# Embedding gathers released by a count of finished matmul products, with one pause for the gram rounds in place of two

## The chip, the cores and the metric

The kernel runs on one core of one Trainium2 chip. The metric is the device time of one call in microseconds (us), with the gathers, the loads of the weights and the store of the result inside it. Times before: a median of 211.72 us over 3 runs (211.63 to 213.06).

## The reference

A small recommender network: 26 embedding lookups for each of 512 samples, the inner products of all pairs of embeddings, and one dense layer over everything.

```python
sparse_embed = emb_tables[field_idx[None, :], x_sparse]     # 512 x 26 x 64, gathered
z = sparse_embed.reshape(B, N_FIELDS * K)                   # 512 x 1664
gram = jnp.einsum('bik,bjk->bij', sparse_embed, sparse_embed)
iu, ju = jnp.triu_indices(N_FIELDS, k=1)
inner = gram[:, iu, ju]                                     # 512 x 325
dnn_in = jnp.concatenate([x_dense, z, inner], axis=-1)      # 512 x 2002
h = jax.nn.relu(dnn_in @ w1 + b1)                           # 2002 x 2002
out = jax.nn.sigmoid(h @ w2 + b2)                           # 512 x 1
```

All is in float32.

## The kernel before

**Tiling.** The batch is four tiles of 128 samples (bt 0 to 3). The 2002 inputs are laid out on 16 row tiles of up to 128: 13 hold the embeddings (two tiles for each group of four fields, one for the last two fields), three hold inner products, dense features and the bias. The 2002 columns of w1 go in two halves, h 0 and h 1. So there are 64 pieces of weights (phase, row tile, half), of 128 x about 1000 numbers, each loaded by SyncE's queue (line 779, 500 KB) into one of five buffers (`RAW`). Each piece is used for two batch tiles in each phase: tiles 0 and 1 in phase A, tiles 2 and 3 in phases B1 (half 1) and B2 (half 0).

**Products.** To keep float32 accuracy, weights and inputs are split in a high and a low part. ScalarE writes `w_hi` (line 848), VectorE `w_lo` = `w_raw` - `w_hi` in two halves (line 930); ScalarE writes `x_hi` (line 874), VectorE `x_lo` (line 960). A *product* is one piece times one batch tile: six matmuls on TensorE, two each of w_hi by x_hi (line 1080), w_lo by x_hi (line 1083) and w_hi by x_lo (line 1086), accumulated in PSUM. There are 128 products, here named p0 to p127 in the order in which TensorE runs them; a name as t11.h0.b0 is row tile 11, half 0, batch tile 0. The last product of an accumulation stands on lines 1070 to 1072.

**Gathers.** GpSimd issues 104 indirect DMAs (line 824), each of 128 rows of 64 numbers into `E`. Two or four of them make an *arrival*, one group of fields for one batch tile. There are 28 arrivals: 0 to 13 for batch tiles 0 and 1, 14 to 27 for tiles 2 and 3. When an arrival has landed, VectorE transposes it to `T` (line 947); then `x_hi` and `x_lo` are made from `T`, and `ET` copies (lines 879 and 965) for the grams. `E` has five places (`ER`), so arrival k waits for the transpose of arrival k-5 (semaphore `turned`).

**Pacing.** From the fifth gather on, each gather is followed by a fill of a small tile, `pace` (line 832), and GpSimd waits for the fill before it goes on. The fills are counted by the semaphore `paced`; loads 4 to 7 of the weights wait for counts of it (`gate_of`), so that they do not all go at once. `HELD_BACK` holds the gathers of arrival 16 until two rounds of grams are done (`gram_done`), and those of arrival 17 until four are.

**Grams.** The inner products come out of eight rounds of small matmuls on TensorE (line 1040), four for batch tiles 0 and 1 (in the middle of the program, among p43 to p50) and four for tiles 2 and 3 (behind p102). They are copied out by ScalarE and VectorE (lines 892 and 978), and come back through DMAs as the inputs of the last three row tiles.

**Order.** The order of the instructions of TensorE, ScalarE, VectorE and SyncE is written by a planner in the program, `make_orders`. It walks through the products in a given list and puts work on each engine by fixed costs, among them a cost per gather: 1.25 us for the first two arrivals and 1.50 behind them. Each engine then runs its list in order; an instruction whose operand is late holds up everything behind it on its engine.

Of the kernel before, what the change touches and what calls it, by code (L numbers as in the profile page):

```python
# [8 lines left out]
F32 = mybir.dt.float32  # L9
# [4 lines left out]
P = 128  # L14
# [46 lines left out]
ER = 5  # L61
PACE = 64
WARM = 25
# [8 lines left out]
LOOK = 0.5  # L72
HELD_BACK = {16: 2, 17: 4}
SOON = 4
GROUPS = P // 4
PER_BANK = 8
# [104 lines left out]
def gate_of(m):  # L181

    return SOON + 1 + 2 * (m - BEHIND)

# [7 lines left out]

INNER_KEYS = [IN_KEY + m for m in range(IT)]

# [3 lines left out]
HOP = 0.08  # L199
# [16 lines left out]
def make_orders():  # L216
# [37 lines left out]
    next_hi = 0  # L254
    e_landed, g_issued = [], []
    pe_done = {}
# [10 lines left out]
    def gather():  # L267

        nonlocal pool_at
        while len(e_landed) < len(ARRIVALS):  # L270
            k = len(e_landed)
            if k >= ER:
                if ("turn", k - ER) not in done:
                    return
                pool_at = max(pool_at, done["turn", k - ER] + HOP)
            if k in HELD_BACK:
                if ("gram", HELD_BACK[k] - 1) not in done:
                    return
                pool_at = max(pool_at, done["gram", HELD_BACK[k] - 1] + HOP)
            for _ in range(GROUP_GATHERS[ARRIVALS[k][1]]):  # L280
                pool_at += 1.25 if k < 2 else 1.50
                g_issued.append(pool_at)
            e_landed.append(pool_at + LAND[min(k, len(LAND) - 1)])
# [24 lines left out]
    def update():  # L308
# [3 lines left out]
        while len(w_landed) < len(pieces):  # L312
            m = len(w_landed)
            if m < EARLY:
                load(m, 1.2)
            else:
                at = 0.0
                if m < BEHIND:
                    at = e_landed[1]
                elif m < GATED:  # L320
                    if gate_of(m) >= len(g_issued):
                        break
                    at = g_issued[gate_of(m)]
                if m >= RAW:
                    if ("lo", m - RAW, 1) not in done:
                        break
                    at = max(at, done["lo", m - RAW, 1] + HOP)
                load(m, max(at, w_landed[-1] - 2.0))
# [168 lines left out]
    while left or ready["act"] or ready["dve"]:  # L497
        engine = min(clock, key=lambda e: clock[e])
        others = min(clock[e] for e in clock if e != engine)
        if engine == "pe":  # L500
# [17 lines left out]
            if best[0] == "product":  # L518
                done[("p",) + best] = end
            else:  # L520
                done["gram", best[1]] = end
# [91 lines left out]
def build(nc, dense_t, idx, base, emb, w1, w2, b2, out, gram_dram):  # L613
    with ExitStack() as ctx:
# [10 lines left out]
        ones = sb("ones", [P, P], F32)  # L625
        pace = sb("pace", [P, PACE], F32)
        warm = sb("warm", [P, 1], F32)
# [29 lines left out]
        ones_ready = sem("ones_ready")  # L657
        paced = sem("paced")
        table_ready = sem("table_ready")
# [105 lines left out]
        def _(sp):  # L765
            sp.dma_start(x_idx[:, 0:SOON], idx[:, 0:SOON]).then_inc(first_idx_landed, 16)
            sp.dma_start(x_idx[:, SOON:N_GATHERS], idx[:, SOON:N_GATHERS]).then_inc(idx_landed, 16)
            for op in SP_OPS:
                if op[0] == "load":
                    m = op[1]  # L770
                    ph, t, h = PIECES[USED[m]]
                    if EARLY <= m < BEHIND:
                        sp.wait_ge(e_landed[1], 16 * GROUP_GATHERS[ARRIVALS[1][1]])
                    elif BEHIND <= m < GATED:
                        sp.wait_ge(paced, gate_of(m) - SOON + 1)
                    if m >= RAW:
                        sp.wait_ge(w_split, 2 * (m - RAW + 1))

                    sp.dma_start(w_raw[:, m % RAW, 0:HALF_W[h]], w1[t, :, HALF_AT[h]:HALF_AT[h] + HALF_W[h]])\
                      .then_inc(w_landed[m % RAW], 16)  # L780
# [32 lines left out]
        def _(pool):  # L813
# [4 lines left out]
            for k, (bt, g) in enumerate(ARRIVALS):  # L818
                if k >= ER:
                    pool.wait_ge(turned, k - ER + 1)  # L820
                if k in HELD_BACK:
                    pool.wait_ge(gram_done, HELD_BACK[k])
                for j in range(GROUP_GATHERS[g]):
                    nc.gpsimd.indirect_dma_start(  # L824
                        out=E[:, k % ER, j, :], out_offset=None, in_=emb_rows,
                        in_offset=bass.IndirectOffsetOnAxis(ap=row_idx[:, at:at + 1], axis=0))\
                      .then_inc(e_landed[k % ER], 16)
                    at += 1
                    if at == SOON:
                        pool.wait_ge(idx_ready, 2)  # L830
                    if at > SOON:
                        nc.gpsimd.memset(pace[:], 0.0).then_inc(paced, 1)  # L832
                        pool.wait_ge(paced, at - SOON)

# [174 lines left out]
        def _(pe):  # L1009
# [6 lines left out]
            for step in PE_OPS:  # L1016
# [27 lines left out]
                if step[0] == "product":  # L1044
# [20 lines left out]
                    if end:  # L1065

                        pe.wait_ge(x_split, x_lo_count(*key_of(step)))
                        for q in (0, 1):
                            pe.wait_ge(w_split, 2 * RANK[n] + q + 1)
                            nc.tensor.matmul(acc[q], xh, hi[:, cols[q]], start=first, stop=False)  # L1070
                            nc.tensor.matmul(acc[q], xh, lo[:, cols[q]], start=False, stop=False)  # L1071
                            last = nc.tensor.matmul(acc[q], xl, hi[:, cols[q]], start=False, stop=True)  # L1072
                            if q == 0:
                                last.then_inc(half_done, 1)
                    else:
# [9 lines left out]
                        for q in (0, 1):  # L1085
                            last = nc.tensor.matmul(acc[q], xl, hi[:, cols[q]], start=False, stop=False)  # L1086
                    if k in RELEASE:
                        last.then_inc(piece_done, 1)
# [70 lines left out]
```

## Time and profile before

| what | value |
| --- | --- |
| median of 3 runs | 211.72 us |
| the profiled execution | 211.94 us, its span 209.7 us |
| busy: TensorE, its weight loads | 201.0, 162.2 us |
| busy: VectorE, ScalarE, GpSimd | 147.7, 129.6, 127.9 us |
| gathers | 104, of 1059 ns on average on GpSimd |
| fills | 100, of 167 ns on average |
| TensorE's granted clock | 0.997 of full speed on average |

The span reaches from the first to the last instruction of the profiled execution; the 2.24 us beside it lie before and after. Busy times of different engines overlap. TensorE's is a share of 96% of the span, GpSimd's 61%, and GpSimd's work ends with the last gather, at about three quarters of the span.

### The profile page before, as it was taken

Reading aid. Unit: us, or ns where it says so; the run is one execution under the profiler, and the core shown is the slowest. Engines: PE = TensorE matmul, PEld = TensorE weight load, DVE = VectorE, ACT = ScalarE, POOL = GpSimd, SP = SyncE. Lnnn points to the kernel's source line nnn. Section 1 sums busy time; section 2 is a strip of 40 time slices with the busy share of each in tenths; the row PEclk is TensorE's granted clock in tenths of the full one; section 3 lists DMA queues with packets and bytes.
Section 4 is the critical chain, followed back from the end, with each engine's and each line's share of the span. In section 5 each row is a group of like instructions: output and inputs, shape, how many; then the busy total and the mean of one; then the engine's idle time right before and its main releaser. Section 6 shows DMA issues by size and latency. Waiting matters only on the chain.

```text
span 209.7 us, 3900 instructions
## 1 busy us (share of the span) xinstructions
PE 201.0 (96%) x1340; PEld 162.2 (77%) x1340; DVE 147.7 (70%) x346; ACT 129.6 (62%) x257; POOL 127.9 (61%) x210
## 2 busy tenths in 40 slices
PE   8999999899989999999999799999999999999993
PEld 8966876678767887776887688888888888788882
DVE  3666664698917769879568899582987698673473
ACT  2774553497918939976475836784899957542201
POOL 4778888887878888758877878878784000000000
PEclk9999999999999999999999999999999999999998
DMA  5387999976673922336886566978597268023100
GB/s 155 96 297 235 323 336 379 327 213 226 163 272 103 279 79 32 116 76 170 259 296 210 135 213 203 317 223 304 155 311 221 87 193 296 9 45 54 33 0 0
DMA packets 15388, 39.00 MB, mean 186 GB/s; under 512 B 3881, under 2 KB 5281, under 8 KB 15369
## 3 DMA queue, kind: packets, MB, share of 16 engines
q1 hardware_dynamic: 11688, 35.27, 50.9%
q0 software_dynamic: 3328, 3.41, 8.0%
q8 instruction: 10, 0.16, 0.3%
q10 hardware_dynamic: 353, 0.08, 0.2%
q14 instruction: 9, 0.07, 0.1%
HBM read 37.71 MB, written 0.69 MB: 183 GB/s over the span
## 4 chain that ended last, share of the span: by engine, by line
PE 65%; POOL 15%; DMA 6%; DVE 5%; issue 5%; ACT 2%; DVEq 0%; POOLq 0%; ACTq 0%
PE slot L1080 19%; PE slot L1083 18%; PE slot L1086 18%; POOL E L824 13%; DMA E<-emb,row_idx 5%; PE slot L1040 4%; PE slot L1070 2%; PE slot L1071 2%; PE slot L1072 2%; DVE G L978 2%; POOL pace L832 2%; DVE w_lo L930 1%; ACT w_hi L848 1%; DMA x_idx<-idx 1%; DVE slot L1004 1%
## 5 line engine op out<-in xcount | busy, mean ns | idle before, releaser
L824 POOL DMA_INDIRECT E<-emb,row_idx x104 | 110.2, 1059 | 31.8 <-POOL pace L832 25.2
L930 DVE TENSOR_TENSOR w_lo<-w_raw,w_hi 128x500 fp32r<-128x500 f32 (+6 forms) x128 | 80.0, 671 | 10.2 <-ACT w_hi L848 9.4
L848 ACT CAST w_hi<-w_raw 128x1000 fp32r<-128x1000 f32 (+6 forms) x64 | 65.3, 1029 | 25.8 <-DMA w_raw<-w 16.9
L1080 PE MATMUL slot<-w_hi,x_hi 128*128 128x500 f32 (+5 forms) x236 | 75.0, 399 | 3.8 <-ACT x_hi L874 2.5
L1083 PE MATMUL slot<-w_lo,x_hi 128*128 128x500 f32 (+5 forms) x236 | 73.1, 390 | 0.0
L1086 PE MATMUL slot<-w_hi,x_lo 128*128 128x500 f32 (+5 forms) x236 | 72.8, 389 | 0.0
L1080 PEld LDWEIGHTS slot<-w_hi,x_hi 128*128 128x128 f32 (+2 forms) x236 | 43.1, 189 | 15.8 <-ACT x_hi L874 5.4
L1083 PEld LDWEIGHTS slot<-w_lo,x_hi 128*128 128x128 f32 (+2 forms) x236 | 44.5, 189 | 9.5 <-DVE w_lo L930 0.4
L1086 PEld LDWEIGHTS slot<-w_hi,x_lo 128*128 128x128 f32 (+2 forms) x236 | 44.5, 189 | 9.3 <-DVE x_lo L960 0.3
L879 ACT COPY ET<-T 32x128 f32<-32x128 f32 (+4 forms) x89 | 32.6, 366 | 2.0
L947 DVE STREAM_TRANSPOSE T<-E 128x256 f32<-128x256 f32 x24 | 10.6, 442 | 21.3 <-DMA E<-emb,row_idx 21.2
L874 ACT CAST x_hi<-T 128x256 fp32r<-128x256 f32 x24 | 9.7, 404 | 18.7 <-DVE T L947 18.6
L832 POOL MEMSET pace<- 128x64 f32 x100 | 16.7, 167 | 0.1
L978 DVE COPY G<-slot 26x208 f32<-26x208 f32 x32 | 11.8, 369 | 6.1 <-PE slot L1040 5.3
L965 DVE COPY ET<-T 32x128 f32<-32x128 f32 (+4 forms) x55 | 14.3, 259 | 1.7
L892 ACT COPY G<-slot 26x208 f32<-26x208 f32 x32 | 10.4, 324 | 8.1 <-PE slot L1040 7.4
L960 DVE TENSOR_TENSOR x_lo<-T,x_hi 128x256 fp32r<-128x256 f32 x24 | 10.1, 421 | 4.2 <-ACT x_hi L874 3.8
L1004 DVE SCALAR_TENSOR_TENSOR slot<-slot,w_all 128x500 f32<-128x500 f32 (+1 forms) x16 | 10.7, 696 | 2.2 <-PE slot L1072 2.0
L1040 PEld LDWEIGHTS slot<-ET 64*64 64x64 f32 x512 | 8.5, 135 | 3.4 <-issue 2.1
L1040 PE MATMUL slot<-ET 64*64 64x52 f32 x512 | 9.5, 221 | 0.4 <-DVE G L978 0.4
L1012 PE MATMUL slot<-ones 128*128 128x128 f32 x50 | 8.8, 360 | 1.0 <-POOL ones L814 1.0
L960 DVE TENSOR_TENSOR x_lo<-x_in,x_hi 117x128 fp32r<-117x128 f32 (+2 forms) x12 | 3.4, 291 | 8.8 <-ACT x_hi L866 8.8
(39 smaller groups left out, 80.0 us busy)
## 6 DMA issues: line engine op xcount, KB each, us to landing
w_raw<-w SPq DMA_DIRECT2D x32, 501.0 KB, 5.0
w_raw<-w SPq DMA_DIRECT2D x32, 500.0 KB, 4.8
E<-emb,row_idx POOLq DMA_INDIRECT x104, 4.0
w_all<-w SPq DMA_DIRECT2D x1, 1001.0 KB, 7.1
gram_dram<-G SPq DMA_DIRECT2D x8, 84.5 KB
x_in<-gram_dram SPq DMA_DIRECT2D x8, 42.0 KB
x_in<-G SPq DMA_DIRECT2D x4, 58.5 KB
x_in<-G SPq DMA_DIRECT2D x4, 19.5 KB
```

The lines of the kernel that those rows point to most:

```text
L824: nc.gpsimd.indirect_dma_start(out=E[:, k % ER, j, :], out_offset=None, in_=emb_rows, in_offset=bass.IndirectOffsetOnAxis(ap=row_idx[:, at ...
L832: nc.gpsimd.memset(pace[:], 0.0).then_inc(paced, 1)
L848: nc.scalar.copy(w_parts(m)[0], w_source(m)).then_inc(w_hi_ready, 1)
L879: nc.scalar.copy(*et_copy(bt, part, i, h, half)).then_inc(et_by_act, 1)
L930: nc.vector.tensor_tensor(lo[:, cols], w_source(m)[:, cols], hi[:, cols].bitcast(F32), ALU.subtract)\
L960: nc.vector.tensor_tensor(lo, src, hi.bitcast(F32), ALU.subtract).then_inc(x_split, 1)
L965: nc.vector.tensor_copy(*et_copy(bt, part, i, h, half)).then_inc(et_by_dve, 1)
L978: nc.vector.tensor_copy(gram_place(bt % 2, s, rnd), gram_view(bt, s, b)).then_inc(g_copied_dve, 1)
L1040: last = nc.tensor.matmul(slot[AUX[bt]][64 * c:64 * c + 64, at:at + 2 * FIELDS], e.rearrange("k s f -> k (s f)"), e[:, :, 0:FIELDS], start ...
L1080: nc.tensor.matmul(acc[q], xh, hi[:, cols[q]], start=first, stop=False)
L1083: nc.tensor.matmul(acc[q], xh, lo[:, cols[q]], start=False, stop=False)
L1086: last = nc.tensor.matmul(acc[q], xl, hi[:, cols[q]], start=False, stop=False)
```

## The change

The fills and their semaphore are gone. Each gather has a number in a list, `ALLOWED`, and waits until TensorE has finished so many products (semaphore `made`, raised by the fifth of a product's six matmuls). The number is that of the first product that uses the gather's arrival, less 12 (`LEAD`), and one more for each further gather of the arrival, never falling. The list begins with 13 gathers that wait for nothing, and goes on 1, 2, 3 for the next three, 4 to 7 for arrival 5, and so on to 36 to 39 for arrival 13; arrival 14 has 52 and 53, arrival 15 has 55 and 56, arrival 16 four times 56, arrival 17 has 56 to 59, and the last arrival has 91, 91, 92 and 93. Loads 4 to 7 wait for 1, 3, 5 and 7 products. The gathers of arrival 16 wait for four rounds of grams; arrival 17 has no pause of its own. The planner counts 1.18 us for a gather, whichever it is, and lets gathers and loads wait for products; with that it writes new orders for all engines.

```diff
-PACE = 64
-HELD_BACK = {16: 2, 17: 4}
+PAUSE, RESUME = 16, 4
 SOON = 4
+LEAD = 12
 def gate_of(m):
-    return SOON + 1 + 2 * (m - BEHIND)
+    return 1 + 2 * (m - BEHIND)
+def make_allowed():
+    products = [s for s in make_todo() if s[0] == "product"]
+    allowed = []
+    for bt, g in ARRIVALS:
+        first = next(n for n, s in enumerate(products) if key_of(s) == (bt, g))
+        for j in range(GROUP_GATHERS[g]):
+            allowed.append(max(first - LEAD + j, allowed[-1] if allowed else 0))
+    return allowed
...
@@ the planner's gather() @@
-            for _ in range(GROUP_GATHERS[ARRIVALS[k][1]]):
-                pool_at += 1.25 if k < 2 else 1.50
-                g_issued.append(pool_at)
+            while gathers < sum(GROUP_GATHERS[g] for _, g in ARRIVALS[:k + 1]):
+                count = ALLOWED[gathers]
+                if count > len(ticks):
+                    return
+                if count:
+                    pool_at = max(pool_at, ticks[count - 1] + HOP)
+                pool_at += 1.18
+                gathers += 1
...
@@ SyncE's loads @@
-                        sp.wait_ge(paced, gate_of(m) - SOON + 1)
+                        sp.wait_ge(made, gate_of(m))
...
@@ GpSimd @@
-                if k in HELD_BACK:
-                    pool.wait_ge(gram_done, HELD_BACK[k])
+                if k == PAUSE:
+                    pool.wait_ge(gram_done, RESUME)
                 for j in range(GROUP_GATHERS[g]):
+                    if at == SOON:
+                        pool.wait_ge(idx_ready, 2)
+                    if ALLOWED[at]:
+                        pool.wait_ge(made, ALLOWED[at])
                     nc.gpsimd.indirect_dma_start(
...
                     at += 1
-                    if at == SOON:
-                        pool.wait_ge(idx_ready, 2)
-                    if at > SOON:
-                        nc.gpsimd.memset(pace[:], 0.0).then_inc(paced, 1)
-                        pool.wait_ge(paced, at - SOON)
...
@@ TensorE, the last product of an accumulation, and any other @@
-                            nc.tensor.matmul(acc[q], xh, lo[:, cols[q]], start=False, stop=False)
+                            low = nc.tensor.matmul(acc[q], xh, lo[:, cols[q]], start=False, stop=False)
+                            if q == 1:
+                                low.then_inc(made, 1)
...
                             last = nc.tensor.matmul(acc[q], xl, hi[:, cols[q]], start=False, stop=False)
+                            if q == 0:
+                                last.then_inc(made, 1)
```

GpSimd's list at arrivals 15 and 16, before:

```order
L824 DMA E<-emb,row_idx 128x64 [waits turned,paced]
L832 MEMSET pace 128x64
L824 DMA E<-emb,row_idx 128x64 [waits paced]
L832 MEMSET pace 128x64
L824 DMA E<-emb,row_idx 128x64 [waits gram_done,turned,paced]
L832 MEMSET pace 128x64
L824 DMA E<-emb,row_idx 128x64 [waits paced]
```

and from the same gather on in the change, up to the first one of arrival 17:

```order
L846 DMA E<-emb,row_idx 128x64 [waits made,turned]
L846 DMA E<-emb,row_idx 128x64 [waits made]
L846 DMA E<-emb,row_idx 128x64 [waits made,gram_done,turned]
L846 DMA E<-emb,row_idx 128x64 [waits made] x3
L846 DMA E<-emb,row_idx 128x64 [waits made,turned]
```

The fills between the gathers are gone, each gather waits for a count of products, and the gather that waits for `gram_done` is the only one that does so.

ScalarE's list around the first rounds of grams, before. `G` is the copy of a gram out of PSUM, `parked` the copy of a finished part of a sum, and `waits turned` marks an `x_hi` that needs a gather's rows; the last such cast here is that of arrival 13:

```order
L874 CAST x_hi<-T 128x2x128 [waits turned]
L892 COPY G<-slot3 26x26x8 [waits gram_done] x4
L848 CAST w_hi<-w_raw 128x1002 [waits piece_done,w_landed0]
L879 COPY ET<-T 32x2x4x8x2 x9
L874 CAST x_hi<-T 128x2x128 [waits turned]
L892 COPY G<-slot3 26x26x8 [waits gram_done]
```

and in the change:

```order
L901 COPY parked<-slot3 128x500 [waits half_done]
L896 COPY ET<-T 32x2x4x8x2 x4
L891 CAST x_hi<-T 128x2x128 [waits turned]
L896 COPY ET<-T 32x2x4x8x2 x3
L865 CAST w_hi<-w_raw 128x1002 [waits piece_done,w_landed0]
L909 COPY G<-slot3 26x26x8 [waits gram_done] x6
```

The cast of the piece of weights into the first buffer, which stood ahead of the cast of arrival 13, stands behind it, with three `ET` copies between them. On TensorE the first two gram rounds move from behind p42 and p44 to behind p43 and p45, the third from behind p49 to behind p48, and the others stay.

## Rows read from the trace of the kernel before

**Rows 1.** The page: engines' busy time; costliest groups; DMA issues with us to landing.

```profile
PE 201.0 (96%) x1340; PEld 162.2 (77%) x1340; DVE 147.7 (70%) x346; ACT 129.6 (62%) x257; POOL 127.9 (61%) x210
...
L1086 PE MATMUL slot<-w_hi,x_lo 128*128 128x500 f32 (+5 forms) x236 | 72.8, 389 | 0.0
...
w_raw<-w SPq DMA_DIRECT2D x32, 501.0 KB, 5.0
```

**Rows 2.** The waits: engine, line, what ended them; us in total, times, longest.

```profile
DVE T L947 <- DMA E<-emb,row_idx: 21.2, 14, 3.9
```

**Rows 3.** Timeline of TensorE at p4, p8, p40: start, us, what.

```profile
19.30 0.62 PE L1080 MATMUL slot<-w_hi,x_hi 128*128 128x500 f32 x2
...
24.74 0.61 PE L1080 MATMUL slot<-w_hi,x_hi 128*128 128x500 f32 x2
...
72.73 0.61 PE L1080 MATMUL slot<-w_hi,x_hi 128*128 128x500 f32 x2
```

**Rows 4.** The chain of waits from 28 to 45: start, us, what.

```profile
30.86 5.77 DMA E<-emb,row_idx
...
36.64 0.46 DVE T L947
...
37.12 0.41 ACT x_hi L874
```

**Rows 5.** Timeline of GpSimd: the third to the sixth gather.

```profile
6.06 0.94 POOL L824 DMA_INDIRECT E<-emb,row_idx  x1 [0.30 <-issue]
7.31 0.98 POOL L824 DMA_INDIRECT E<-emb,row_idx  x1 [0.30 <-issue]
8.59 0.94 POOL L824 DMA_INDIRECT E<-emb,row_idx  x1 [0.30 <-issue]
...
9.97 1.07 POOL L824 DMA_INDIRECT E<-emb,row_idx  x1 [0.27 <-POOL pace L832]
```

**Rows 6.** Windows 94.10 to 160.20: tile E (DVE, POOL), tile w_lo (PE, PEld, DVE).

```profile
94.10:160.20 66.10, 4.85 (x11) 47.18 (x44) 1.00 0.74 234
...
94.10:160.20 66.10, 29.57 (x94) 17.50 (x93) 32.90 (x54) 1.00 0.74 234
```

**Rows 7.** VectorE's splits: one in the timeline, and all of line 930 (ns min/median/max).

```profile
88.79 0.68 DVE L930 TENSOR_TENSOR w_lo<-w_raw,w_hi 117x502 fp32r<-117x502 f32 x1
...
L930 DVE TENSOR_TENSOR w_lo<-w_raw,w_hi x128: 634/674/684, 6.8 to 190.5; 128x500 fp32r<-128x500 f32 x78, 128x502 fp32r<-128x502 f32 x26, 117x500 fp32r<-117x500 f32 x6, 123x500 fp32r<-123x500 f32 x6
```

**Rows 8.** Timeline of GpSimd: a held gather, arrival 17's first, the last.

```profile
88.97 1.33 POOL L824 DMA_INDIRECT E<-emb,row_idx  x1 [0.27 <-POOL pace L832]
...
94.10 0.95 POOL L824 DMA_INDIRECT E<-emb,row_idx  x1 [2.25 <-PE slot L1040]
...
159.22 0.95 POOL L824 DMA_INDIRECT E<-emb,row_idx  x1 [0.27 <-POOL pace L832]
```

**Rows 9.** Timeline of TensorE: fourth gram round, p55's first and third pair, p102.

```profile
92.10 1.18 PE L1040 MATMUL slot<-ET 64*64 64x52 f32 x64 [0.21 <-DVE G L978]
...
99.53 0.61 PE L1080 MATMUL slot<-w_hi,x_hi 117*128 117x500 f32 x2
...
100.44 0.61 PE L1086 MATMUL slot<-w_hi,x_lo 117*128 117x500 f32 x2
...
165.30 0.62 PE L1080 MATMUL slot<-w_hi,x_hi 128*128 128x500 f32 x2
```

**Rows 10.** Timeline of VectorE and ScalarE: the last arrival's transpose and cast.

```profile
162.76 0.45 DVE L947 STREAM_TRANSPOSE T<-E 128x256 f32<-128x256 f32 x1 [0.96 <-DMA E<-emb,row_idx]
...
164.67 0.40 ACT L874 CAST x_hi<-T 128x256 fp32r<-128x256 f32 x1
```

**Rows 11.** Timeline of ScalarE in the gram stage: a weights' cast, nine ET copies.

```profile
79.82 1.03 ACT L848 CAST w_hi<-w_raw 128x1002 fp32r<-128x1002 f32 x1 [0.19 <-PE slot L1086]
80.88 2.95 ACT L879 COPY ET<-T 32x128 f32<-32x128 f32 x9
```

**Rows 12.** Tile E from 74 to 80: gathers' time to landing.

```profile
DMA to landing us min/median/max: 2.4/2.6/3.5
```

More of the change, by code:

```diff
@@ L191, in part_of @@
     return next(p for p, (a, b) in enumerate(ET_PARTS) if a <= g < b)
+ALLOWED = make_allowed()
 INNER_KEYS = [IN_KEY + m for m in range(IT)]
@@ L254, in make_orders @@
     next_hi = 0
-    e_landed, g_issued = [], []
+    e_landed, ticks, gathers = [], [], 0
     pe_done = {}
@@ L267, in gather @@
     def gather():
-        nonlocal pool_at
+        nonlocal pool_at, gathers
         while len(e_landed) < len(ARRIVALS):
@@ L275, in gather @@
                 pool_at = max(pool_at, done["turn", k - ER] + HOP)
-            if k in HELD_BACK:
-                if ("gram", HELD_BACK[k] - 1) not in done:
+            if k == PAUSE:
+                if ("gram", RESUME - 1) not in done:
                     return
-                pool_at = max(pool_at, done["gram", HELD_BACK[k] - 1] + HOP)
-            for _ in range(GROUP_GATHERS[ARRIVALS[k][1]]):
-                pool_at += 1.25 if k < 2 else 1.50
-                g_issued.append(pool_at)
+                pool_at = max(pool_at, done["gram", RESUME - 1] + HOP)
+            while gathers < sum(GROUP_GATHERS[g] for _, g in ARRIVALS[:k + 1]):
[6 more added lines that the diff above has]
+                gathers += 1
             e_landed.append(pool_at + LAND[min(k, len(LAND) - 1)])
@@ L320, in update @@
                 elif m < GATED:
-                    if gate_of(m) >= len(g_issued):
+                    if gate_of(m) > len(ticks):
                         break
-                    at = g_issued[gate_of(m)]
+                    at = ticks[gate_of(m) - 1]
                 if m >= RAW:
@@ L519, in make_orders @@
                 done[("p",) + best] = end
+                ticks.append(end)
             else:
@@ L625, in build @@
         ones = sb("ones", [P, P], F32)
-        pace = sb("pace", [P, PACE], F32)
         warm = sb("warm", [P, 1], F32)
@@ L657, in build @@
         ones_ready = sem("ones_ready")
-        paced = sem("paced")
+        made = sem("made")
         table_ready = sem("table_ready")
@@ L820, in _ @@
                     pool.wait_ge(turned, k - ER + 1)
-                if k in HELD_BACK:
-                    pool.wait_ge(gram_done, HELD_BACK[k])
+                if k == PAUSE:
+                    pool.wait_ge(gram_done, RESUME)
                 for j in range(GROUP_GATHERS[g]):
+                    if at == SOON:
+                        pool.wait_ge(idx_ready, 2)
+                    if ALLOWED[at]:
+                        pool.wait_ge(made, ALLOWED[at])
                     nc.gpsimd.indirect_dma_start(
```

## The prediction

> **What bounds the kernel now.** I read the page first, then the waits, then the timelines of TensorE and GpSimd, and last the windows of the second half. TensorE is busy 96% of the span [rows 1], so in the long run the kernel is bound by products, and any gain must come out of TensorE's few gaps. The waits tell where they come from: VectorE's transpose waits 21.2 us for gathered rows, 14 times, up to 3.9 us [rows 2]. TensorE starts its fifth product (p4, counted from p0) at 19.30, p8 at 24.74: 1.36 a product when nothing is late. p40 starts at 72.73 [rows 3]; 36 products at 1.36 are 48.96, and 53.43 went by, so **4.47 us are lost before p40**. The chain of waits there runs through a gather's landing (30.86 to 36.63) into a transpose [rows 4]: arrivals 4 to 10 come just too late, because four gathers at about 1.5 take longer than four products (5.44).
>
> GpSimd's step is the quantity to get right. Without a fill it is 1.25 (6.06 to 7.31): 0.95 of gather and 0.30 of gap. With a fill the gap is a fill and 0.27: from the end of the gather at 8.59 (9.53) to the next at 9.97 it is 0.44 [rows 5]. So a fill costs 0.14 a gather. The rest of a step of 1.5 is the gather itself, whose mean is 47.18 / 44 = 1.072 from 94.10 to 160.20 [rows 6], not 0.95. 
>
> In the second half GpSimd is the pacer too. The first gather of arrival 17 starts at 94.10, after the fourth round of grams, and the last of all at 159.22 [rows 8]: 43 steps of 1.514. Product 102, the first to use the last arrival, starts at 165.30, right behind its operand's cast (164.67 to 165.07) [rows 9, 10]. From there on nothing waits for gathers.
>
> **The change, part by part.**
>
> *Fills gone.* My step is 1.25 plus the holds that stay. VectorE spends 32.90 of 66.10 us, half, on splits [rows 6]. A gather that starts anywhere in a split of 0.68 and ends 0.83 after the split's end, where it needs 0.95 at least, is on average 0.22 longer; half of them meet one: 0.11. So **1.36 a step**. The bounds are 1.25 (no hold) and 1.38 (the mean of 1.072 and the gap of 0.30, rounded up); 1.36 is taken because the split of the weights, that makes the holds, stays as dense as it was. A split itself lasts 634 to 684 ns in all 128 cases [rows 7], so nothing is charged to VectorE.
>
> The Trainium skill ("SBUF — State Buffer", section "Who interferes with whom") says that a VectorE instruction with two SBUF inputs contends with a GpSimd instruction that reads SBUF, not with one that only writes. By that rule a fill, which only writes, was never in the way, and taking the fills away leaves each hold in place, against the hope of 1.25; the held gather of the trace (1.33) agrees. By the one, the step stays 1.36 and the time is the sum below; by the other (1.25) it would be 211.5. The same section says that whichever is issued first has the shared ports for its whole instruction and the other fully blocks; by that a gather would lengthen a split by up to its own 0.95, which 128 splits of at most 684 ns contradict.
>
> *First half.* At 1.36 four gathers take 5.44, as long as four products: arrivals 4 to 10 come in time. The gather before p16 was issued at 30.86; now the twentieth starts at 8.59 + 15 x 1.36 = 29.0, and 6.7 from issue to the cast's end, as before (30.86 to 37.53), gives 35.7 against p16's 19.30 + 12 x 1.36 = 35.6. **-4.47**, with a remnant of up to 1 if a landing is slow. The count does not bind: the gather for count 39 could go at p38, 19.30 + 34 x 1.36 + 1.3 = 66.8, and GpSimd comes to the 52nd at 8.59 + 47 x 1.36 = 72.5.
>
> *Loads 4 to 7* now wait for counts 1, 3, 5, 7. Count 7 is p6's fifth matmul: 19.30 + 2.72 + 1.30 = 23.3. Landing 5.0 [rows 1], cast 1.03 [rows 11], split 0.68: 30.0, and its first product is p13 at 24.74 + 5 x 1.36 = 31.5. Nothing, covered by 1.5 us; loads behind it on SP's queue have the rhythm of their buffers and more room. If a landing took 1.5 longer, that much.
>
> *Gram stage.* The change shifts the first two gram rounds back by a product and rewrites ScalarE's order. The cast of the weights for the product before the second gram round (t11.h0.b0, p45) stood ahead of arrival 13's cast, and now stands behind it, so it waits for a landing. The 52nd gather starts at 72.5; landing 2.6 [rows 12], transpose 0.45 [rows 4], cast 0.40 [rows 10], 0.1 between them: 76.05; three copies of 0.33 and the weights' cast of 1.03 [rows 11]: 78.1. p45 is due at 19.30 + 39 x 1.36 + 1.36 + 1.18 + 1.36 = 76.2 (the gram round's 1.18: [rows 9]). **+1.8**, bounds 0 and 3.9 (the longest wait for a landing [rows 2]).
>
> *The pause.* Before, arrival 16 went after two rounds of grams and arrival 17 after four. Now all four gathers of arrival 16 wait for the fourth round and for count 56, and so does the second of arrival 15 (the 56th gather) for the count. p55 starts at 99.53 - 4.47 + 1.8 = 96.9; its fifth matmul is done 0.91 + 0.39 later [rows 1, 9], at 98.2. From TensorE to GpSimd the trace has one row: a gram round ends at 93.28 and the gather starts at 94.10, 0.82 later [rows 8, 9] (at least the 0.27 behind a fill). So the 56th gather starts at 99.0, where before the 61st started at 94.10. 48 steps to the last: 99.0 + 48 x 1.36 = **164.3, against 159.22: +5.1**. The later pause costs more than the fills give back: 43 steps save 0.154 each, 6.6, but the queue starts 4.9 later and with 5 gathers more (6.8).
>
> *The tail.* p102 took 165.30 - 159.22 = 6.08 behind the last gather, of which 0.23 was slack: 5.85. It now starts at 164.3 + 5.85 = 170.15, +4.85, though TensorE could be there at 96.9 + 47 x 1.36 = 160.8: more than 9 us of waiting, in the stretch of arrivals 18 to 27. Of the 5.85, 1.46 lie between the transpose's end (163.21) and the cast (164.67) [rows 10], on ScalarE's other work, and may shrink: -1.4 to 0. Behind p102 all is as before: 0 to +1.
>
> **Sum.** The profiled run took 211.94 (span 209.7 and 2.24 around it), 0.22 above the median of 211.72. 211.94 + 4.85 = **216.8**.
>
> **The rivals.** Break-even: 99.0 + 48c + 5.85 = 165.30 at c = 1.26, close to the unfilled step; c decides, 0.48 us for each 0.01.
>
> *Faster.* The holds vanish: splits go by TensorE's rhythm and gathers now too, so that the two may fall into step and miss each other. At c = 1.25 and no late cast in the gram stage the last gather starts at 97.2 + 60 = 157.2, p102 at 163.05, 2.25 earlier: 209.7. With the shortest gather and gap of the rows (0.94 + 0.27 = 1.21), 207.7. Against it: 1.072 is the mean of 44 gathers beside just this work, and half of all moments lie in a split. It decides below c = 1.21 with the stall of 1.8, below 1.25 without. Chance 0.16.
>
> *No change that shows.* c between 1.21 and 1.30 with the stall of 1.8, up to 1.33 without it: 209.6 to 213.8. For it: the holds fall to half, as they may where GpSimd runs in a rhythm that follows each hold. Chance 0.22.
>
> *Forecast.* c of 1.30 to 1.38 with the stall: 213.9 to 217.7, with the tail's upper bound 218.7. Chance 0.49.
>
> *Worse.* The planner that wrote the new orders counts 1.18 a gather, so transposes stand early in VectorE's order and casts in ScalarE's; each one that waits for rows holds the weights' splits behind it. With c = 1.38, and the gram stage at its bound of 3.9, p102 is at 101.1 + 66.2 + 5.85 = 173.2: 219.8, and each further late pair of splits, 1.36, comes on top. Chance 0.13.
>
> *That the change does not do what it says* can be: the count is set twelve products ahead of use, but GpSimd is later than that up to the 52nd gather, so for the first half it paces nothing, and the gathers go as fast as GpSimd can. This is in the sum already; the count acts where arrivals 14 to 16 stand, and only there.
>
> About 1%, 2.1 us, is what a measurement of this kernel can tell from no change. Faster than 209.6: 0.16; within: 0.22; slower than 213.8: 0.62. The range of **209.0 to 219.8** takes in the forecast, the middle case, the edge of the faster one and the worse one up to its worked figure; outside lie some 0.2.
>
> **What would show it.** The mean gather of the changed kernel times its gap: 1.36 a step from the pause to the last gather, the gather's mean still near 1.07. Gaps of TensorE before p40 gone. A wait of TensorE's of 1 to 4 us around the second gram round, on a cast of weights. The 56th gather between 97 and 101. TensorE waiting some 9 us in all from p67 to p102 for casts of arrivals 18 to 27, first 2 us at arrival 18. It is wrong if the step is 1.25, if the splits grow longer where gathers no longer pause, or if the loads 4 to 7 arrive late.

## The result, and the profile after

The changed kernel takes a median of **219.52 us** over 10 runs (218.26 to 220.41), the kernel before 212.25 over its 10. The ratio is **1.0341, with a 95% interval of 1.0307 to 1.0376**: slower. The forecast was 216.8, with a range of 209.0 to 219.8. The median lies above the band that was called likeliest (213.9 to 217.7, with the tail's upper bound 218.7).

The first profiled execution of the changed kernel was a disturbed one (222.35), so all rows of after come from a second profiled execution of the same kernel (218.77, span 216.4). Against the profile of before (211.94) that is 6.83 more.

The page, with the engines' busy time and the gathers:

```profile
PE 202.4 (94%) x1340; PEld 163.2 (75%) x1340; DVE 145.3 (67%) x341; ACT 130.6 (60%) x262; POOL 110.7 (51%) x110
...
L846 POOL DMA_INDIRECT E<-emb,row_idx x104 | 109.6, 1054 | 54.9 <-PE slot L1105 26.8
```

Against [rows 1], TensorE's share fell from 96% to 94%, and GpSimd is 17 us less busy, the fills. A gather is as long as it was, 1.054. GpSimd now waits 26.8 us for TensorE. The waits (us in total, times, longest) say where:

```profile
DVE T L964 <- DMA E<-emb,row_idx: 34.8, 16, 4.5
...
POOL E L846 <- PE slot L1105: 26.8, 18, 21.6
```

The transposes wait for rows 34.8 us in place of 21.2 [rows 2], and 21.6 of GpSimd's waiting are one wait. The timeline of GpSimd shows it (start, us, what, and in brackets the idle time before and what ended it):

```profile
72.71 1.12 POOL L846 DMA_INDIRECT E<-emb,row_idx  x1 [0.30 <-issue]
95.45 1.36 POOL L846 DMA_INDIRECT E<-emb,row_idx  x1 [21.61 <-PE slot L1105]
...
100.80 0.94 POOL L846 DMA_INDIRECT E<-emb,row_idx  x1 [0.30 <-issue]
...
165.17 0.99 POOL L846 DMA_INDIRECT E<-emb,row_idx  x1 [0.30 <-issue]
```

The 52nd gather goes at 72.71, then GpSimd stands idle until TensorE has counted 52 products. The 56th starts at 100.80, the last at 165.17, where before the last started at 159.22 [rows 8]. 48 steps in 64.37 are 1.341 each. Where the time went is read from TensorE's timeline at p4, p40, p55, p94 and p102:

```profile
19.33 0.61 PE L1099 MATMUL slot<-w_hi,x_hi 128*128 128x500 f32 x2
...
70.25 0.62 PE L1099 MATMUL slot<-w_hi,x_hi 128*128 128x500 f32 x2
...
98.84 0.62 PE L1099 MATMUL slot<-w_hi,x_hi 117*128 117x500 f32 x2
...
161.11 0.72 PE L1099 MATMUL slot<-w_hi,x_hi 128*128 128x500 f32 x2 [0.62 <-ACT x_hi L891]
...
172.13 0.62 PE L1099 MATMUL slot<-w_hi,x_hi 128*128 128x500 f32 x2
```

| stretch | before | after | difference | forecast |
| --- | --- | --- | --- | --- |
| p4 to p40 | 53.43 | 50.92 | -2.51 | -4.47 |
| p40 to p55 (the gram stage) | 26.80 | 28.59 | +1.79 | +1.8 |
| p55 to p102 | 65.77 | 73.29 | +7.52 | +7.5 |
| p102 to the end | 44.4 | 44.3 | -0.1 | 0 |

(Before from [rows 3, 9]; a forecast of 73.25 from p55 to p102 is 170.15 - 96.9.) So the first stretch is the one whose size was missed, by 2.0 us, and 218.77 less 216.8 is 2.0. Its largest wait stands at p12, for the rows of arrival 4. The twelfth and the sixteenth gather (GpSimd), and p12 (TensorE):

```profile
17.89 1.28 POOL L846 DMA_INDIRECT E<-emb,row_idx  x1 [0.30 <-issue]
...
24.28 0.94 POOL L846 DMA_INDIRECT E<-emb,row_idx  x1 [0.30 <-issue]
...
31.47 0.72 PE L1099 MATMUL slot<-w_hi,x_hi 128*128 128x500 f32 x2 [1.07 <-ACT x_hi L891]
```

From the twelfth gather (17.89) to the sixteenth (24.28), the last of arrival 4, a step takes 1.60: VectorE has eight splits between 17.72 and 23.15.

### The profile page after: what moved, and what is told of

It reads as the page before. It is cut to its first block, busy times and chain, and to the rows that moved or that the text cites. A ratio compares the mean times of both kernels' runs of the same rounds, so it can differ in the third digit from the quotient of the medians.

```text
span 220.0 us, 3799 instructions
## 1 busy us (share of the span) xinstructions
PE 204.9 (93%) x1340; PEld 165.9 (75%) x1340; DVE 145.5 (66%) x341; ACT 130.3 (59%) x262; POOL 112.8 (51%) x110
## 4 chain that ended last, share of the span: by engine, by line
PE 68%; DMA 16%; DVE 5%; POOL 4%; issue 3%; ACT 3%; DVEq 0%; POOLq 0%
PE slot L1099 19%; PE slot L1102 18%; PE slot L1105 18%; DMA E<-emb,row_idx 11%; DMA w_raw<-w 5%; PE slot L1057 4%; PE slot L1029 4%; POOL E L846 4%; DVE w_lo L947 2%; PE slot L1036 2%; ACT w_hi L865 1%; PE slot L1088 1%; PE slot L1087 1%; PE slot L1091 1%; ACT ET L896 1%
## 5 line engine op out<-in xcount | busy, mean ns | idle before, releaser
L846 POOL DMA_INDIRECT E<-emb,row_idx x104 | 111.7, 1074 | 56.4 <-issue 27.4
L1102 PE MATMUL slot<-w_lo,x_hi 128*128 128x500 f32 (+5 forms) x236 | 74.9, 398 | 0.1
L865 ACT CAST w_hi<-w_raw 128x1000 fp32r<-128x1000 f32 (+6 forms) x64 | 64.3, 1028 | 17.4 <-DMA w_raw<-w 13.0
L1105 PE MATMUL slot<-w_hi,x_lo 128*128 128x500 f32 (+5 forms) x236 | 74.3, 397 | 0.0
L1099 PEld LDWEIGHTS slot<-w_hi,x_hi 128*128 128x128 f32 (+2 forms) x236 | 44.0, 192 | 21.3 <-ACT x_hi L891 7.5
L1105 PEld LDWEIGHTS slot<-w_hi,x_lo 128*128 128x128 f32 (+2 forms) x236 | 45.7, 194 | 9.7 <-DVE x_lo L977 0.3
L1102 PEld LDWEIGHTS slot<-w_lo,x_hi 128*128 128x128 f32 (+2 forms) x236 | 45.4, 192 | 10.0 <-DVE w_lo L947 0.8
L982 DVE COPY ET<-T 32x128 f32<-32x128 f32 (+3 forms) x52 | 12.9, 248 | 1.6
L883 ACT CAST x_hi<-x_in 117x128 fp32r<-117x128 f32 (+2 forms) x12 | 3.5, 299 | 11.0 <-DMA x_in<-G 6.1
L1029 PEld LDWEIGHTS slot<-ones 128*128 128x128 f32 x50 | 8.4, 269 | 1.0 <-POOL ones L832 1.0
```

Of the source, the lines that this page charges most:

```text
L846: nc.gpsimd.indirect_dma_start(out=E[:, k % ER, j, :], out_offset=None, in_=emb_rows, in_offset=bass.IndirectOffsetOnAxis(ap=row_idx[:, at ...
L865: nc.scalar.copy(w_parts(m)[0], w_source(m)).then_inc(w_hi_ready, 1)
L982: nc.vector.tensor_copy(*et_copy(bt, part, i, h, half)).then_inc(et_by_dve, 1)
L1029: nc.tensor.matmul(slot[0][:, 0:P], ones[:], ones[:], start=True, stop=True)
```

## The experiments

Theory 1, from the prediction: fills out gives back the early waits; GpSimd's step stays near 1.36, as splits still hold gathers; and the release of arrivals 14 to 17 is too late for that step. Rivals: the clock, the new orders, the single pause, and that spacing by fills was worth something. Each kernel was timed in 3 rounds beside the kernel before; medians and ratios are of those runs. There were three such sets, with the kernel before at 212.67 (again, no_fills, early_gates, one_pause), 211.78 (pause_no_count, cost_136, one_input, earlier_replanned) and 212.12 (no_fills_loads, cost_136_no_count, fills_back), so medians of different sets compare to within 0.9 us.

**The changed kernel again.** No edit.

> The changed kernel itself, for a second profile. All theories: 218 to 220.5 us. Theory 1 (the gathers of arrivals 14 to 17 are released too late, and GpSimd's step stays near 1.36): the 56th gather starts at 100 to 103 and the last at 166 to 169. Theory 2 (the clock falls after TensorE's waits, and that is the loss): wherever TensorE waits over 2 us, the products behind are longer than 1.36; if there is no such stretch in this profile and the time is the same, the clock is no part of the 3.4%.

219.09 us, ratio 1.0347 [1.0168, 1.0526]. The 56th gather starts at 100.80, as theory 1 has it, and the last at 165.17, 0.8 earlier than it has it. There is one stretch of a lower clock, behind TensorE's longest wait. The windows of the span (busy time of PE, PEld, DVE, ACT, POOL, then the granted clock, DMA share, GB/s), and TensorE's timeline in them:

```profile
120.00:125.00 5.00, 3.00 (x12) 2.18 (x12) 3.29 (x10) 2.46 (x3) 3.78 (x5) 1.00 0.50 168
125.00:130.00 5.00, 4.31 (x12) 3.47 (x13) 3.58 (x8) 0.40 (x1) 3.78 (x5) 0.66 0.27 44
...
123.01 0.62 PE L1105 MATMUL slot<-w_hi,x_lo 128*128 128x500 f32 x2
125.69 0.92 PE L1099 MATMUL slot<-w_hi,x_hi 128*128 128x500 f32 x2 [2.06 <-ACT x_hi L891]
126.41 1.04 PE L1102 MATMUL slot<-w_lo,x_hi 128*128 128x500 f32 x2
...
129.63 0.61 PE L1105 MATMUL slot<-w_hi,x_lo 128*128 128x500 f32 x2
```

After a wait of 2.06 a pair of matmuls takes 1.04 in place of 0.61, until 129.6. The windows put the mean clock of those 5 us at 0.66, and p72 and p73 take 2.39 and 1.99 in place of 1.36, 1.7 us together. But TensorE waits again at p79, 1.28 us, for arrival 21, and the chain of work that ended last, followed back from the last instruction, runs from 123.49 to 138.30 through gathers, a landing of 4.76 and that arrival's transpose and cast, not through these matmuls. So here the slow products only shortened the wait at p79, and this profile shows no part of the 3.4% that is the clock's; no run took the clock away by itself.

**The kernel before without its fills.**

```diff
...
-                        sp.wait_ge(paced, gate_of(m) - SOON + 1)
+                        sp.wait_ge(made, 1 + 2 * (m - BEHIND))
...
-                    if at > SOON:
-                        nc.gpsimd.memset(pace[:], 0.0).then_inc(paced, 1)
-                        pool.wait_ge(paced, at - SOON)
...
```

TensorE raises `made` as in the change.

> The kernel before, its orders and its two pauses (2 and 4 gram rounds), only without the fills; loads 4 to 7 wait for 1, 3, 5 and 7 products as in the change. Theory 1: the early waits go (3 to 4.5 us), the last gather starts at about 90 + 43 x 1.36 = 149, long before use, so TensorE is the bound: 205.5 to 208.5 us. Rival A (the fills space the gathers' transfers from the loads' transfers, without them rows land later and nothing is won): 211 to 213. Rival B (a step of 1.36 but the loss lies in the fills' absence itself): over 214.

211.69 us, ratio 0.9975 [0.9933, 1.0017]: rival A's number, and theory 1 misses. In the second half it holds in part: the last gather starts at 154.44, earlier than before though later than the 149 expected, and p55 to p102 takes 65.03 in place of 65.77. But p4 to p40 takes 53.94, no less than before, though the gathers are up to 6 us earlier (the 52nd at 72.80 in place of 78.75). VectorE and ScalarE in their timelines:

```profile
41.65 1.27 DVE L925 TENSOR_TENSOR w_lo<-w_raw,w_hi 128x502 fp32r<-128x502 f32 x2 [2.58 <-ACT w_hi L843]
...
43.68 0.44 DVE L942 STREAM_TRANSPOSE T<-E 128x256 f32<-128x256 f32 x1
...
40.59 1.03 ACT L843 CAST w_hi<-w_raw 128x1002 fp32r<-128x1002 f32 x1 [2.57 <-DMA w_raw<-w]
```

The transpose at 43.68, arrival 6's, waited for nothing of its own (its rows had landed at 40.37); it stands behind splits that wait for casts, which wait 2.57 for a load. So at this place it is the loads, in line ahead of the transposes, that are late now.

**Loads 6 and 7 earlier.** The same kernel, with

```diff
-                        sp.wait_ge(made, 1 + 2 * (m - BEHIND))
+                        sp.wait_ge(made, (1, 3, 4, 5)[m - BEHIND])
```

> As no_fills, but loads 4 to 7 wait for 1, 3, 4 and 5 products in place of 1, 3, 5 and 7, so that loads 6 and 7 go at about 19 and 20.5, near the 17 and 20 of the kernel before, in place of 20.5 and 23.3. Theory L (no_fills won nothing because its loads of weights came late and everything behind them in line on VectorE with them): 207.5 to 210 us, the early waits mostly gone. Theory O (the old orders set a transpose behind splits, and that is the limit whatever the loads do): 211 to 212.5 us.

210.02 us, ratio 0.9933 [0.9892, 0.9974]: 1.7 us below the one above by the medians, 0.9 by the ratios, whose intervals overlap. p4 to p40 takes 51.93, 2.0 less, but p55 to p102 takes 66.65, 1.6 more. The number lies at the upper edge of theory L and below theory O's 211; 51.93 is still 3 us over 36 products at 1.36. So in these profiles the loads are worth 2 us of the first stretch, of which little is left at p102; the rest of the early waits stays with the old orders, or with transfers that are full anyway. The windows from 18 to 24 and 24 to 32, of before, of the change, and (18 to 24) of this kernel, show how busy the DMA engines are (columns as above):

```profile
18.00:24.00 6.00, 6.00 (x28) 5.00 (x27) 4.41 (x8) 3.28 (x4) 4.91 (x9) 1.00 0.75 246
24.00:32.00 8.00, 7.81 (x34) 6.17 (x34) 6.34 (x12) 5.00 (x7) 6.61 (x12) 1.00 1.00 343
```

```profile
18.00:24.00 6.00, 6.00 (x28) 5.01 (x27) 5.49 (x11) 3.43 (x5) 5.06 (x4) 1.00 0.40 109
24.00:32.00 8.00, 6.93 (x31) 5.45 (x30) 2.73 (x6) 3.04 (x4) 5.90 (x6) 1.00 0.95 319
```

```profile
18.00:24.00 6.00, 6.00 (x29) 4.97 (x28) 4.32 (x8) 2.97 (x5) 4.78 (x5) 1.00 0.68 200
```

The DMA engines are full, or nearly, from 24 to 32 in every one (1.00, 0.95, and 0.93 in this kernel). With loads 6 and 7 held for counts 5 and 7 they are busy only 40% from 18 to 24 in the changed kernel, where before it was 75%, and 68% here: time in which a load could have gone. In the change loads 6 and 7 go at 20.65 and 23.38, in place of 16.93 and 20.06, and three more directly behind.

**The new orders with the old release.** The change with the pauses of before and no counts on gathers:

```diff
+HELD_BACK = {16: 2, 17: 4}
...
-                if k == PAUSE:
-                    pool.wait_ge(gram_done, RESUME)
+                if k in HELD_BACK:
+                    pool.wait_ge(gram_done, HELD_BACK[k])
...
-                    if ALLOWED[at]:
-                        pool.wait_ge(made, ALLOWED[at])
```

> The change with its new orders, but no gather waits for a count, and the pauses are those of before (arrival 16 for two gram rounds, arrival 17 for four). Theory 1: the late release is most of the loss; the wait in the gram stage that comes from the new orders stays (2 to 4 us), so 208 to 213 us. Rival (the new orders are the loss, the gates are not): over 216. If under 207.5, the orders cost nothing either.

213.78 us, ratio 1.0122 [0.9972, 1.0272]; p55 to p102 takes 66.57 in place of 73.29, p40 to p55 29.41. So the release (counts and pause together) is most of the loss, 5.3 us, and the loss in the gram stage stays, as theory 1 says; the time is a little above its range.

**One pause, no counts.** Only the last hunk of the edit above, the removed count, so the pause is that of the change.

> The change with its new orders and its one pause (arrival 16 for four gram rounds), but no gather waits for a count. Theory 1a (the count is what releases arrivals 14 to 16 too late): as early_gates, 212.5 to 215.5 us, since the 57th gather can start at 94 instead of 102. Theory 1b (the one pause is): over 217.5 us.

213.10 us, ratio 1.0080 [1.0046, 1.0114]: **6.0 us below the change (5.7 by the ratios), and no more than with two pauses**. The 57th gather starts at 94.38, the last at 158.23. It is the count that comes too late, not the pause (1a); the pause leaves a trace only in the profiles, where p55 to p102 takes 68.24 in place of 66.57.

**One pause under the old orders.** The kernel before without fills, with `if k == 16: pool.wait_ge(gram_done, 4)` in place of the two pauses.

> As no_fills, but the gathers of arrival 16 wait for all four gram rounds (one pause as in the change), with no count on any gather and the orders of before. Theory 1: 47 steps of 1.36 from about 90 bring the last gather to 154, use is at about 160: no more than 1 us over no_fills, since it is the count that is late for arrivals 14 and 15. Rival (the single pause is the loss): 4 us or more over no_fills.

215.94 us, ratio 1.0226 [1.0075, 1.0377], 4.2 over the one with two pauses: the rival's number, and theory 1 misses. The last gather starts at 160.01, which is not the cause: p102 has 2.1 us of room. Timelines of VectorE and TensorE:

```profile
103.11 0.45 DVE L942 STREAM_TRANSPOSE T<-E 128x256 f32<-128x256 f32 x1 [4.31 <-DMA E<-emb,row_idx]
103.48 0.25 DVE L955 TENSOR_TENSOR x_lo<-x_in,x_hi 117x128 fp32r<-117x128 f32 x1
...
103.78 0.72 PE L1083 MATMUL slot<-w_hi,x_lo 117*128 117x502 f32 x2 [2.21 <-DVE x_lo L955]
```

VectorE waits 4.31 for arrival 16's rows at a transpose that nobody needs yet; behind it stands an x_lo that TensorE does need, and TensorE waits 2.21, with a slower clock after it (0.70 on average from 103 to 108). Here the pause costs by what stands behind the transpose in the order, not by when the rows are used.

**Orders planned for 1.36.** The change with one number of the planner: `pool_at += 1.36` in place of 1.18.

> The change, with 1.36 us a gather in the planner in place of 1.18, so other orders; counts and pause as in the change. Theory 1 (late release and GpSimd's step set the second half): the last gather still starts at 164 to 167, and the time is no more than 2 us below 219. Rival (the orders, planned for gathers that come faster than they do, are the loss: instructions that wait for rows stand ahead of splits and casts that could go): 210 to 215 us.

214.77 us, ratio 1.0155 [1.0084, 1.0226], 4.3 below the change: the rival's number. The last gather starts at 164.25, as theory 1 says, yet the time fell by more than it allows. Part of it is the gram stage: 26.23 from p40 to p55 in place of 28.59. There the change waits for the copy `parked`, for the weights' cast, and inside the next pair for the split that follows this cast (TensorE, ScalarE, then VectorE, and the window of the pair):

```profile
77.10 1.18 PE L1057 MATMUL slot<-ET 64*64 64x52 f32 x64 [1.26 <-ACT parked L901]
...
80.63 0.69 PE L1099 MATMUL slot<-w_hi,x_hi 128*128 128x502 f32 x2 [0.78 <-ACT w_hi L865]
81.26 1.08 PE L1102 MATMUL slot<-w_lo,x_hi 128*128 128x502 f32 x2
...
76.11 0.58 ACT L901 COPY parked<-slot 128x500 f32<-128x500 f32 x1
76.71 1.30 ACT L896 COPY ET<-T 32x128 f32<-32x128 f32 x4
78.04 0.41 ACT L891 CAST x_hi<-T 128x256 fp32r<-128x256 f32 x1
78.47 0.96 ACT L896 COPY ET<-T 32x128 f32<-32x128 f32 x3
79.46 1.03 ACT L865 CAST w_hi<-w_raw 128x1002 fp32r<-128x1002 f32 x1
...
80.52 1.27 DVE L947 TENSOR_TENSOR w_lo<-w_raw,w_hi 128x502 fp32r<-128x502 f32 x2 [1.01 <-ACT w_hi L865]
...
80.60:82.00 1.40, 1.27 (x4) 0.64 (x5) 1.40 (x3) 1.30 (x5) 0.00 (x0) 1.00 0.00 0
```

The pair at 81.26 takes 1.08 because its second matmul stands behind the second half of the split, which ends at 81.79; the granted clock is 1.00 there.

With 1.36 the cast of the weights stands ahead of arrival 13's again, and none of these waits is there (the gram round at 74.72, p45 at 77.31, both without a wait before them):

```profile
74.72 1.18 PE L1057 MATMUL slot<-ET 64*64 64x52 f32 x64
...
77.31 0.62 PE L1099 MATMUL slot<-w_hi,x_hi 128*128 128x502 f32 x2
```

The other 2 us came in smaller pieces on both sides of the gram stage and were not taken apart; the planner also moved products of TensorE, so that the last arrival is first used by p104 in place of p102.

**Both: orders for 1.36 and no counts.**

> The orders of cost_136 and its one pause, but no gather waits for a count. If the two losses (counts, and orders planned for 1.18) are independent: 219.1 less 4.3 (cost_136) less 6.0 (pause_no_count) is 208.8, so 207.5 to 210.5 us. If the orders of cost_136 fit only gathers that come as late as the counts let them: 212 or more.

210.38 us, ratio 0.9919 [0.9887, 0.9952]: inside the range for independent losses, 1.6 above what both gains together would leave (208.8).

**Splits with one operand.**

```diff
-                    nc.vector.tensor_tensor(lo[:, cols], w_source(m)[:, cols], hi[:, cols].bitcast(F32), ALU.subtract)\
+                    nc.vector.tensor_scalar(lo[:, cols], w_source(m)[:, cols], 0.0, 1.0, ALU.add, ALU.mult)\
```

> The change, but each split on VectorE reads one operand (w_raw) in place of two, by an addition of 0 and a product with 1; so w_lo is not the low part, and the result is not the reference's. If a gather is held by an instruction with two operands in SBUF: the gathers' mean falls from 1.07 to 0.95 to 0.96, the step to 1.25, the last gather comes 4 to 6 us earlier and the time is 213 to 216 us. If any VectorE work holds them, or none does: mean still 1.05 or more, time 218 to 220.

213.19 us, ratio 1.0083 [1.0054, 1.0112], 5.9 below the change. Windows from the 56th gather to the last, tile E (DVE, POOL), of the change and of this kernel, and its splits on the page:

```profile
100.80:166.20 65.40, 5.51 (x13) 50.73 (x49) 0.97 0.66 212
```

```profile
97.39:159.60 62.21, 5.33 (x13) 47.57 (x49) 0.97 0.69 226
...
L947 DVE TENSOR_SCALAR w_lo<-w_raw 128x500 fp32r<-128x500 f32 (+6 forms) x128 | 49.4, 426 | 16.4 <-ACT w_hi L865 16.2
```

A gather takes 0.971 on average in place of 1.035, and 48 steps from 97.39 to 158.65 are 1.276 each in place of 1.341: holds cost time, and with fewer or shorter ones the kernel is faster. But a hold does not need the second operand. The split is shorter here (0.426 for 0.67), and a gather that begins in one is held as before (timelines of VectorE and GpSimd):

```profile
112.60 1.47 DVE L947 TENSOR_SCALAR w_lo<-w_raw 128x500 fp32r<-128x500 f32 x4
...
113.81 1.08 POOL L846 DMA_INDIRECT E<-emb,row_idx  x1 [0.30 <-issue]
```

The last of these four splits ends at 114.07 and the gather at 114.89, 0.82 later, as behind splits with two operands (0.83 at 88.97 before). So the gain fits the shorter split; a split of that length with two operands was not run. The Trainium skill ("SBUF — State Buffer", section "Who interferes with whom") has a VectorE instruction with one SBUF input not contend with GpSimd, outside some faster modes. The gathers held here do not bear that out, unless this split runs in such a mode, which no row names.

**The fills back in the change.** Fills, their semaphore and their wait behind each gather, as before.

> The change with the fills back behind each gather (orders, counts and pause as in the change). If a fill costs 0.14 a gather wherever GpSimd is the pacer: 48 x 0.14 = 6.7 us in the second half and a few us more ahead of the gram stage, 225 to 230 us. If counts and pause alone set the second half and the step does not matter: under 221.

231.08 us, ratio 1.0891 [1.0851, 1.0930], a little more than expected: 12.0 over the change. From the 56th gather (106.62) to the last (177.46) a step is 1.476, 0.135 more than without, 6.5 us in 48 steps; the rest is ahead of it, where p55 starts 5.2 later. A fill costs what was worked out for it, where GpSimd is the pacer.

**A version with early release and orders for the real step.** No fills, counts 16 and from arrival 14 on 24 products ahead of use, arrival 16 held for two rounds of grams, loads 4 to 7 at 1, 3, 4 and 5, and a planner with 1.30 a gather, later landings and other rules of patience:

```diff
-PATIENCE = 0.5
+PATIENCE = 1.0
...
-LOOK = 0.5
-PAUSE, RESUME = 16, 4
+LOOK = 0.3
+HELD_BACK = {16: 2}
...
-LEAD = 12
+LEAD, LEAD_2 = 16, 24
...
-LAND = (1.5, 2.0, 1.9, 1.9, 3.1)
+LAND = (1.5, 2, 2.5, 3.5, 5)
...
-                pool_at += 1.18
+                pool_at += 1.3
...
```

> No fills; orders planned with 1.30 us a gather, later landings (1.5, 2, 2.5, 3.5, 5) and more patience; counts 24 products ahead of use from arrival 14 on and 16 before; one pause of arrival 16 for two gram rounds; loads 4 to 7 wait for 1, 3, 4 and 5 products. Theory 1 (fills out is worth the early waits, if release and orders fit the real step): the last gather starts before 152, TensorE waits nowhere over 1 us behind p55: 204 to 209 us. Rival A (without fills nothing is won, gathers and loads then land later): 211 or more.

207.32 us, **ratio 0.9800 [0.9750, 0.9849]: faster than both kernels**. TensorE at p55 and p102, and the 56th and the last gather:

```profile
96.92 0.61 PE L1100 MATMUL slot<-w_hi,x_hi 117*128 117x500 f32 x2
...
161.07 0.62 PE L1100 MATMUL slot<-w_hi,x_hi 128*128 128x500 f32 x2
...
76.88 0.94 POOL L847 DMA_INDIRECT E<-emb,row_idx  x1 [0.30 <-issue]
...
147.02 1.05 POOL L847 DMA_INDIRECT E<-emb,row_idx  x1 [0.30 <-issue]
```

p55 to p102 is 64.15, 1.365 a product: no wait is left there. The 56th gather goes at 76.88 in place of 100.80, and 14 us lie between the last gather and its use. The first stretch is no shorter than in the change (51.18 from p4 to p40). Several things were changed at once, so this run does not say what each is worth.

## Why the prediction was right or wrong

The sign and the main mechanism held: the count releases the gathers too late for the step that GpSimd has. The sum was 2 us short of the profiled execution's time, the median lies above the band called likeliest, and of the terms some were mis-sized.

- **The step of a gather.** 1.36 was worked out from the share of splits; 1.341 was measured. That is 0.9 us in 48 steps. The step is not a constant of the gather: splits fill 26.06 of 65.40 us here, 40% in place of half, since TensorE waits, and 0.40 x 0.22 is 0.09.
- **The early waits: the step that failed.** -4.47 was taken, -2.51 came. The sentence that failed is "arrivals 4 to 10 come in time": p12 starts 1.24 late, for arrival 4, and p20 0.43. Of the 1.24, 0.73 is the gather, which starts at 24.28 where 8.59 + 11 x 1.36 gives 23.55; the mean step hides four steps of 1.60 behind splits that stand close together. By the 52nd gather (72.71, worked out 72.5) the mean is right again. Another 0.45 is what follows: 7.15 from issue to the cast's end in place of 6.7, with the rows down at 30.51, 6.2 behind the issue.
- **Loads 4 to 7.** "Nothing, covered by 1.5 us" looked at load 7's own use, and load 7 was in time (landed 26.95). It did not look at the other transfers: two loads went 3 to 4 us later, the DMA engines stood at 40% before 24 and were nearly full behind it, and rows shared that. Under the old orders the later loads cost 2.0 in this stretch (53.94 against 51.93). For the change it stays open whether they did: one_input's loads 6 and 7 go as late (20.64 and 23.37), yet with shorter splits its sixteenth gather starts at 22.64, p4 to p40 takes 49.18, and nothing waits behind p4; earlier_replanned's go at 19.10 and 20.45, and its p12 still waits 1.38.
- **The gram stage.** +1.8 was worked out and +1.79 measured, with only a part from where it was put: 0.78 is the weights' cast behind arrival 13's; 1.26 is the copy `parked`, behind a row of `ET` copies, which the prediction did not look at; and the split behind the cast stretches a pair to 1.08 in place of 0.61. That the number fits is luck.
- **The count.** The 56th gather started 1.96 behind p55, worked out 2.1, and 165.17 is 0.9 from the 164.3 worked out for the last. Taking the counts away gave 6.0 us, so this is where most of the loss is. The prediction named count and pause in one breath; the pause by itself costs nothing that the medians show under the new orders (213.10 against 213.78), and 4.2 us under the old ones.
- **The tail.** It was to be bound by the last arrival: 5.85 from its gather to p102. It took 6.96, but not for that: arrival 27's cast is done 1.46 before p102 starts. TensorE waited last at p94, for arrival 25. The sum over the stretch came out at 73.29 against 73.25 because three errors (hop -0.1, step -0.9, tail +1.1) cancel, which is luck too.
- **The rivals.** The "worse" one, late transposes with other work behind them, was real: orders planned for 1.36 gave 4.3 us (4.1 by the ratios). It stood in the prediction as an addition to a slow case, while it was part of the likeliest. The "faster" one, c = 1.25 with no holds, did not come: a gather still took 1.05, and 1.035 from the 56th to the last. That counts would pace nothing ahead of the 52nd gather held: TensorE's count is named only here and there as what ended a gap of 0.30.
- **The clock** was no term at all. It fell once, for p72 and p73, and cost 1.7 us there, ahead of a wait that the gathers set; nothing here puts it among the causes of the loss.

## What to carry to other kernels

A release by a count is only as good as the step that follows it: 48 gathers at 1.34 need 64 us, and 12 products ahead of use are 16 us, so the lead has to grow with the number of gathers in a row that one engine still has to issue. An order that a planner writes with a wrong cost makes its own waits, at places that have nothing to do with the change; plan with the step that the trace shows, holds included. A mean step is right for 48 gathers and can be wrong for the four that decide a wait: where the work that holds them is bunched, take the step from there. And when a transfer is moved later and still comes in time, look at how full the queue is behind it, since the transfers behind it may pay; here that was seen under the old orders alone.

## What the runs showed of the hardware

TensorE's granted clock was 1.00 in every stretch of the kernel before that was looked at from 8 to 205, where the longest wait between two matmuls behind p4 is 1.33. In the changed kernel its mean fell to 0.66 over 5 us behind a wait of 2.06, and was back at 1.00 in the next 5, with TensorE at work throughout. A pair of matmuls took 1.04 at the lower of its two levels (1.2 GHz) and 0.61 at the full one (2.4 GHz). A wait as long did not always do it: in early_gates TensorE waits 2.20 at the same product, and the clock stays at 1.00 (TensorE's timeline, and the window as above):

```profile
125.53 0.72 PE L1098 MATMUL slot<-w_hi,x_hi 128*128 128x500 f32 x2 [2.20 <-ACT x_hi L890]
...
125.00:130.00 5.00, 4.47 (x20) 3.74 (x21) 4.49 (x9) 1.87 (x5) 3.78 (x5) 1.00 0.40 113
```

In fills_back even a wait of 2.82 is followed by pairs at the full clock (1.00 from 130 to 140). The wait's length alone does not tell, then.

A gather can be held by several splits in a row. In pause_no_count three splits run back to back, and a gather that starts while the first one runs ends 0.82 after the last (96.66 + 1.85 = 98.51; 96.88 + 2.45 = 99.33). The timelines of VectorE and GpSimd:

```profile
96.66 1.85 DVE L945 TENSOR_TENSOR w_lo<-w_raw,w_hi 117x500 fp32r<-117x500 f32 x3
...
96.88 2.45 POOL L844 DMA_INDIRECT E<-emb,row_idx  x1 [0.30 <-issue]
```

In the sum holds of more than one split were left out.
